# Where the softmax of two cross-attention layers is normalised: probabilities on GpSimd with sums by VectorE, in place of a second product on TensorE

### What is the reference?

```python
q_h = q_h * DK ** (-0.5)
scores = jnp.einsum('bhqd,bhkd->bhqk', q_h, k_h)
mask0 = memory_mask[:, None, :, :] == 0
scores = jnp.where(mask0, -jnp.inf, scores)
attn = jax.nn.softmax(scores, axis=-1)
attn = jnp.where(mask0, 0.0, attn)
ctx = jnp.einsum('bhqk,bhkd->bhqd', attn, v_h)
ctx = ctx.transpose(0, 2, 1, 3).reshape(b, t1, H * DK)
return ctx @ Wout + bout
```

### What does the change do?

The sums of the exponentials are taken by VectorE over the free dimension of `pr`, one reduction for each half; their reciprocals have 8 columns for each half. GpSimd multiplies `pr` in place by the reciprocal, before the transposes. The products with `unit` are gone, and what VectorE did with the denominators in `pyo` becomes a copy (or a product with one column). Scores, maximum and subtraction run three halves ahead in place of two, and the exponential two in place of one; on TensorE the input projection and the transpose of `x` change places between the two halves of a sequence. No semaphore between engines other than those named in the diff is new.

```diff
@@ tensor: turn, values, slot
-                    pe.wait_ge(s["exp_ready"], u.k + 1)
+                    pe.wait_ge(s["norm_ready"], u.k + 1)
...
                     for i in range(QH):
                         for q in range(NQ):
-                            mm(pyo[W4 * q:W4 * q + W4, 0:T], va[b.p][:, q, W4 * i:W4 * i + W4],
-                               prT[b.p][q][:, i * T:(i + 1) * T], start=i == 0, stop=i == QH - 1)
-                    for i in range(QH):
-                        for q in range(NQ):
-                            ins = mm(pyo[W4 * q:W4 * q + W4, 2 * T:3 * T], unit[:, W4 * i:W4 * i + W4],
+                            ins = mm(pyo[W4 * q:W4 * q + W4, 0:T], va[b.p][:, q, W4 * i:W4 * i + W4],
                                      prT[b.p][q][:, i * T:(i + 1) * T], start=i == 0, stop=i == QH - 1)
...
-                    if u.plus(2).real():
-                        scores(u.plus(2))
+                    if u.plus(3).real():
+                        scores(u.plus(3))
                     if u.real():
                         turn(u)
                     if u.h == 0:
-                        if u.seq.plus(2).real():
-                            project_in(u.seq.plus(2))
+                        if u.seq.plus(3).real():
+                            turn_x(u.seq.plus(3))
                         if last.real():
                             values(last)
                     else:
+                        if u.seq.plus(3).real():
+                            project_in(u.seq.plus(3))
                         if last.real():
                             project_out(last)
-                        if u.seq.plus(3).real():
-                            turn_x(u.seq.plus(3))
@@ scalar: slot (the copies of project_in and turn_x change places likewise)
-                    e1 = u.plus(1)
+                    e2 = u.plus(2)
...
@@ vector: slot
-                    a = u.plus(2)
+                    d, a = u.plus(1), u.plus(3)
...
-                        V.reciprocal(rden[:, :], pyo[:, 2 * T:3 * T]).then_inc(s["rden_ready"], 1)
-                        dve.wait_ge(s["rden_ready"], o.n + 1)
...
-                            V.tensor_tensor(cT[:, :], rden[:, :], pyo[:, 0:T], ALU.mult).then_inc(s["cT_ready"], 1)
+                            V.tensor_copy(cT[:, :], pyo[:, 0:T]).then_inc(s["cT_ready"], 1)
...
+                    if d.real():
+                        dve.wait_ge(s["exp_ready"], d.k + 1)
+                        V.tensor_reduce(den[d.p][d.h][:, :], pr[d.p][d.h][:, :, :], AX.X, ALU.add
+                                        ).then_inc(s["den_ready"], 1)
                     if a.real():
...                     (the maximum)
+                    if d.real():
+                        dve.wait_ge(s["den_ready"], d.k + 1)
+                        if due(d.k - 3):
+                            dve.wait_ge(s["norm_ready"], d.k - 3)
+                        V.reciprocal(rden[d.p][d.h][:, :], den[d.p][d.h][:, :]).then_inc(s["rden_ready"], 1)
...                     (the subtraction)
@@ gpsimd: slot
-                    if u.h == 1 and m.real():
+                    d = u.plus(1)
+                    if u.h == 0 and m.real():
...                     (kd; then va, as before in the slots with u.h == 1)
+                    if d.real():
+                        pool.wait_ge(s["rden_ready"], d.k + 1)
+                        P.tensor_tensor(pr[d.p][d.h][:, :, :], pr[d.p][d.h][:, :, :], bc(rden[d.p][d.h][:, :], 2, TC),
+                                        ALU.mult).then_inc(s["norm_ready"], 1)
```

More of the change, by code:

```diff
@@ L932, in cross_attention_layer @@
         top = [[A.sb(f"top{p}{h}", [128, H2]) for h in range(2)] for p in range(2)]
-        unit = A.sb("unit", [TC, QH * VSTEP])
-        rden = A.sb("rden", [128, T])
+        den = [[A.sb(f"den{p}{h}", [128, H2]) for h in range(2)] for p in range(2)]
+        rden = [[A.sb(f"rden{p}{h}", [128, H2]) for h in range(2)] for p in range(2)]
         pr = [[A.sb(f"pr{p}{h}", [128, H2, TC]) for h in range(2)] for p in range(2)]
@@ L943, in cross_attention_layer @@
             aggr ve_ready rstd xh_ready xb_ready t_mm xT_ready qkv_mm q_ready v_ready kd_ready s_mm
-            top_ready sub_ready exp_ready rden_ready unit_ready pt_mm prT_ready y_mm cT_ready
+            top_ready sub_ready exp_ready den_ready rden_ready norm_ready pt_mm prT_ready y_mm cT_ready
             o_mm x_ready stats out_of_ready va_zero""".split()}
@@ L1025, in values @@
                     pe.wait_ge(s["prT_ready"], NQ * (b.n + 1))
-                    if isinstance(b.n, int) and b.n == 0:
-                        pe.wait_ge(s["unit_ready"], 1)
                     pe.wait_ge(s["v_ready"], b.n + 1)
@@ L1071, in slot @@
                 def slot(u):
-                    e1 = u.plus(1)
-                    if e1.real():
-                        act.wait_ge(s["sub_ready"], e1.k + 1)
-                        buf = pr[e1.p][e1.h]
+                    e2 = u.plus(2)
+                    if e2.real():
+                        act.wait_ge(s["sub_ready"], e2.k + 1)
+                        buf = pr[e2.p][e2.h]
                         A_(buf[:, :, :], buf[:, :, :], ACT.Exp).then_inc(s["exp_ready"], 1)
@@ L1082, in slot @@
                             A_(prT[u.p][Q2 * u.h + e][:, :], pt[e][0:TC, :], ACT.Copy).then_inc(s["prT_ready"], 1)
-                    m, n = u.seq.plus(2), u.seq.plus(3)
-                    if u.h == 0 and m.real():
+                    m = u.seq.plus(3)
+                    if u.h == 1 and m.real():
                         act.wait_ge(s["qkv_mm"], m.n + 1)
@@ L1094, in slot @@
                         A_(v_raw[m.p][:, :], pqkv[0:TC, V0:X0], ACT.Copy).then_inc(s["q_ready"], 1)
-                    if u.h == 1 and n.real():
-                        act.wait_ge(s["t_mm"], n.n + 1)
+                    if u.h == 0 and m.real():
+                        act.wait_ge(s["t_mm"], m.n + 1)
+                        if due(m.n):
+                            act.wait_ge(s["qkv_mm"], m.n)
                         A_(xT[:, :], pqkv[:, X0:X0 + T], ACT.Copy).then_inc(s["xT_ready"], 1)
@@ L1123, in slot @@
                 def slot(u):
-                    a = u.plus(2)
-                    m, n, o = u.seq.plus(2), u.seq.plus(3), u.seq.plus(-1)
+                    d, a = u.plus(1), u.plus(3)
+                    m, n, o = u.seq.plus(2), u.seq.plus(4), u.seq.plus(-1)
                     if u.h == 1 and o.real():
@@ L1128, in slot @@
                         if due(o.n):
-                            dve.wait_ge(s["cT_ready"], o.n)
-                        V.reciprocal(rden[:, :], pyo[:, 2 * T:3 * T]).then_inc(s["rden_ready"], 1)
-                        dve.wait_ge(s["rden_ready"], o.n + 1)
-                        if due(o.n):
                             dve.wait_ge(s["o_mm"], o.n)
                         if full_mask:
-                            V.tensor_tensor(cT[:, :], rden[:, :], pyo[:, 0:T], ALU.mult).then_inc(s["cT_ready"], 1)
+                            V.tensor_copy(cT[:, :], pyo[:, 0:T]).then_inc(s["cT_ready"], 1)
                         else:
-                            V.scalar_tensor_tensor(cT[:, :], rden[:, :], some[:, bass.ds(o.n, 1)], pyo[:, 0:T],
-                                                   ALU.mult, ALU.mult).then_inc(s["cT_ready"], 1)
+                            V.tensor_scalar(cT[:, :], pyo[:, 0:T], some[:, bass.ds(o.n, 1)], None, ALU.mult
+                                            ).then_inc(s["cT_ready"], 1)
+                    if d.real():
+                        dve.wait_ge(s["exp_ready"], d.k + 1)
+                        V.tensor_reduce(den[d.p][d.h][:, :], pr[d.p][d.h][:, :, :], AX.X, ALU.add
+                                        ).then_inc(s["den_ready"], 1)
                     if a.real():
@@ L1152, in slot @@
                                         ALU.subtract).then_inc(s["sub_ready"], 1)
-                    if u.h == 0 and n.real():
+                    if u.h == 1 and n.real():
                         if isinstance(n.n, int) and n.n == EARLY:
@@ L1183, in _ @@
                     P.memset(va[p][:, :, :], 0.0).then_inc(s["va_zero"], 1)
-                P.memset(unit[:, :], 0.0).then_inc(s["va_zero"], 1)
                 pool.wait_ge(W.loaded, W.all())
-                pool.wait_ge(s["va_zero"], 3)
-                P.memset(unit[:, :].rearrange("p (i x) -> p i x", x=VSTEP)[:, :, 0:DKX], 1.0
-                         ).then_inc(s["unit_ready"], 1)
+                pool.wait_ge(s["va_zero"], 2)
                 def slot(u):
                     c, m, r = (u.seq.plus(k) for k in (1, 2, 4))
-                    if u.h == 1 and m.real():
+                    d = u.plus(1)
+                    if u.h == 0 and m.real():
                         if isinstance(m.n, int) and m.n == 0:
@@ L1207, in slot @@
                                         ALU.add).then_inc(s["v_ready"], 1)
-                    if u.h == 1 and r.real():
+                    if d.real():
```

(4 more changed lines are left out.)

### Where does the old version spend its time?

The page is one execution under the profiler, slowest core; times in us unless marked ns, Lnnn a source line. Parts: engine busy times, 40 slices in busy tenths (PEclk is TensorE's granted clock), DMA queues, the critical chain, the costliest instruction groups (busy, mean ns, idle before and its releaser), DMA issues. The chain is left out here.

```text
span 2448.3 us, 44194 instructions
## 1 busy us (share of the span) xinstructions
PE 2052.2 (84%) x13760; PEld 1281.7 (52%) x13760; DVE 1851.9 (76%) x2871; ACT 1408.7 (58%) x2582; POOL 1431.0 (58%) x1094
## 2 busy tenths in 40 slices
PE   3888888888888887799965685799999998998486
PEld 1333334333333332577744574466666666776476
DVE  5999999999999998477745242688888876777444
ACT  4666676666666663366643353466666664665254
POOL 4788878887878887233245354455555543332546
PEclk7999999999999999799978798899999998999588
DMA  4222222222222222200011221000000001000442
GB/s 121 75 76 74 72 75 75 71 73 72 75 69 74 74 74 60 72 12 12 8 53 43 83 75 54 9 9 9 9 9 9 7 1 58 12 12 13 141 146 72
DMA packets 104423, 130.71 MB, mean 53 GB/s; under 512 B 33668, under 2 KB 65718, under 8 KB 103632
## 3 DMA queue, kind: packets, MB, share of 16 engines
q1 hardware_dynamic: 95600, 111.19, 15.7%
q0 software_dynamic: 8192, 17.59, 2.0%
q10 hardware_dynamic: 512, 0.53, 0.1%
HBM read 111.16 MB, written 25.20 MB: 56 GB/s over the span
## 5 line engine op out<-in xcount | busy, mean ns | idle before, releaser
L829 POOL TENSOR_TENSOR m_hc<-m_h,m_cs 128x1024 f32<-128x1024 f32 x256 | 603.1, 2360 | 183.0 <-DVE m_h L739 166.5
L739 DVE TENSOR_TENSOR_SCAN m_h<-m_da,m_pdb 128x1024 f32<-128x1024 f32 x256 | 585.3, 2286 | 27.7 <-DVE m_pdb L711 3.9
L432 PE MATMUL m_py<-m_hc,ident 128*128 128x512 f32 x1024 | 506.1, 618 | 1.9 <-POOL m_hc L829 1.9
L614 ACT ACTIVATE m_da<-m_dt,m_aneg 128x508 f32<-128x508 f32 x512 | 331.9, 709 | 115.2 <-DVE m_h L739 102.4
L711 DVE TENSOR_TENSOR m_pdb<-m_du,m_pdb 128x1024 f32<-128x1024 f32 x256 | 309.2, 1208 | 26.2 <-PE m_pdb L419 17.0
L432 PEld LDWEIGHTS m_py<-m_hc,ident 128*128 128x128 f32 x1024 | 199.3, 197 | 222.0 <-issue 211.8
L1082 ACT ACTIVATE x_prT<-x_pt 77x512 f32<-77x512 f32 x256 | 138.1, 587 | 134.8 <-PE x_pt L984 134.1
L1198 POOL TENSOR_TENSOR x_kd<-x_kT,x_hm 128x308 f32<-128x308 f32 x64 | 45.2, 706 | 276.4 <-ACT x_v_raw L1094 276.4
L419 PE MATMUL m_pdb<-m_bcrow,m_sel 96*128 96x512 bf16 x256 | 101.6, 398 | 111.0 <-DVE m_h L739 111.0
L2077 POOL TENSOR_TENSOR d_r<-d_mean_sq,minus_half 128x20 f32<-128x20 f32 x32 | 113.6, 3551 | 134.5 <-DVE d_mean_sq L2048 134.5
L2069 POOL TENSOR_TENSOR d_pr<-d_pr,d_rden 128x512 f32<-128x512 f32 x128 | 130.6, 1041 | 49.4 <-DVE d_rden L1991 49.4
(11 more groups left out here) (308 smaller groups left out, 4484.0 us busy)
## 6 DMA issues: line engine op xcount, KB each, us to landing
m_cs<-crow SPq DMA_DIRECT2D x256, 256.0 KB, 3.1
f_row<-f_sorted SPq DMA_DIRECT2D x24, 400.0 KB
c_row<-c_sorted SPq DMA_DIRECT2D x40, 144.0 KB
d_back<-c_routed SPq DMA_DIRECT2D x32, 128.0 KB
f_sorted<-in_F_blank SPq DMA_DIRECT2D x9, 400.0 KB
cw_gud<-in_C_gud SPq DMA_DIRECT2D x1, 3456.0 KB
x<-in_x SPq DMA_DIRECT2D x8, 256.0 KB, 5.0
fw_w<-in_F_w SPq DMA_DIRECT2D x1, 2048.0 KB, 8.5
```

Of the source, the lines that this page charges most:

```text
L432: ins = mm(py[:, c, :], S.ident[:, :], hc[n % BUF][:, c, :], start=False, stop=n == NS - 1)
L614: A_(dst, src, ACT.Exp, scale=aneg[:, d, c, n:n + 1]).then_inc(s["da_ready"], 1)
L739: V.tensor_tensor_scan(h[n % BUF][:, way], da[n % BUF][:, d:d + CH * GT][:, way], pdb[:, b:b + 2, :].rearrange("p c t -> p (c t)")[:, way] ...
L829: P.tensor_tensor(hc[n % BUF][:, :, :], h[n % BUF][:, :].rearrange("p (c t) -> p c t", c=CH), bc(cs[n % BUF][:, :], 1, CH), ALU.mult).then ...
```

### How fast was the old version?

| what | value |
|---|---|
| median of three runs | 2447.15 us (2442.89 to 2455.66) |
| the profiled execution: own time | 2450.26 us |
| the profiled execution: span of the trace | 2448.3 us |
| PE / DVE / ACT / POOL busy over the whole span | 84% / 76% / 58% / 58% |
| mean granted TensorE clock over the span | 0.926 |
| first cross layer, roughly | 980 to 1262 us |
| second cross layer, roughly | 1990 to 2275 us |

### What was expected?

The limit was to pass from TensorE to VectorE, about 6.1 us a sequence: 0.55 us gained for each of 64 sequences, 35 us, less some 3 us in each layer, gives 29 us and 2418 us (range 2396 to 2446).

### What happened to the run time?

The edit cost 1.9% of the run time.

| | before | after |
|---|---|---|
| median, the two run side by side | 2449.0 us (10 runs) | 2494.49 us (10 runs) |
| ratio after to before | | 1.0189 (95% interval 1.0166 to 1.0212) |
| profiled execution: span | 2448.3 us | 2499.7 us |
| DVE / POOL busy over the span | 76% / 58% | 78% / 63% |
| mean granted TensorE clock over the span | 0.926 | 0.914 |

The change made the kernel 1.9% slower. To see where, take the tile `kd`, which GpSimd makes once for each sequence.

What follows compares the result with a forecast made beforehand.

Steps and rivals of the forecast that it cites:

- TensorE was the limit before: Full part of both cross layers: TensorE busy 97.79 of 100 us and 119.80 of 120 us, at clock 1.00.
- the new operations: Per sequence: two sums about 0.75 us each, two reciprocals 0.20 us (VectorE), two products about 1.25 us each (GpSimd).
- the sum: The whole forecast: about 6.1 us a sequence, 29 us gained over both layers, 2418 us.
- 6.67 us for a sequence before: Starting point in the first cross layer's full part: a stretch of 100 us holds 15 sequences.
- VectorE's work at 6.05 us: Per sequence: 5.14 us, less 1.0 us, plus 1.9 us of new work, making VectorE the new limit.
- The filling of the deeper pipeline: Loss in each layer for filling and draining the deeper pipeline, some 3 us, taken off the 35 us gain.
- GpSimd ... 4.6 us, no limit: GpSimd per sequence: two products of about 1.25 us on top of 2.1 us, 4.6 us, so not limiting.
- the scores now run a half further ahead, and that covers it: GpSimd's work between reciprocal and transposes lengthens the chain; scores running further ahead were to hide it; no separate cost.
- The prediction's way to a slower kernel: VectorE's in-order queue stalls on exponentials, scores, output projections: 6.9 us a sequence, about 2468 us; chance of slower 0.11.

### Why was the prediction wrong?

The forecast was 2418 us, 29 us faster; measured was 1.9% slower, 2494.49 against 2449.0 us. The main cause: GpSimd's new product blocks two `tensor_scalar` instructions of VectorE that go from SBUF to SBUF, `xh` and `out_of`, which end only after it where they start beside it. They take 643 and 618 ns in place of 338 and 196, and `out_of`, late at the end of VectorE's slot, then holds up TensorE's scores. With both faults removed the kernel took 2404.58 us, a ratio of 0.9837 to before.

**What held.** TensorE was the limit before, and the new operations were sized well: a sum took 782 ns (forecast 750), a small reciprocal 193 ns (200), a product on GpSimd 1215 ns (1250). With the two instructions moved ahead of the reciprocal that releases the product, and the mask made one sequence earlier, a sequence took 5.99 us in the full stretch of the first layer (forecast 6.1) and the gain was 40 us (forecast 29). So the sum was a good forecast of the change without its two faults, but in part by luck.

It took 6.67 us for a sequence before (15 in 100 us), where the starts of `kd` are 6.79 us apart. It put VectorE's work at 6.05 us and made VectorE the limit. With both faults removed VectorE was busy 94.83 of 100 us, 5.68 us of a sequence, and TensorE 97.22, so a passing of the limit to VectorE is not shown. The filling of the deeper pipeline, put with the draining at 3 us in each layer, does show in that kernel: by the starts of `kd`, the first four periods took 2.5 us longer than before in the first layer and 4.2 us in the second. In the change as it stands they took 0.5 and 2.2 us longer, a small part of the 51 us lost.

**The first step that failed: "GpSimd ... 4.6 us, no limit".** As a sum of busy time it is right (GpSimd was busy 57.85 of 100 us), but it treats GpSimd and VectorE as independent. The prediction read GpSimd's cost from its own rows alone and took every other VectorE instruction over unchanged. In the trace, `xh` and `out_of` end 0.06 to 0.08 us after GpSimd's product whenever they start beside it. VectorE's large operations are not lengthened: the subtraction, which reads PSUM, takes 800 ns beside the product and 799 ns before the change. The sum over `pr` takes 782 ns in the changed kernel, where it mostly runs beside none, and 784 ns with the product held back until `xh` or `out_of` is done, where 124 of the 128 sums run at least in part beside one. A third `tensor_scalar`, which reads PSUM, takes 0.35 us wholly beside that product and 0.34 us behind it in the changed kernel.

The Trainium skill states this as a rule: by "SBUF — State Buffer", section "Who interferes with whom", VectorE and GpSimd share a pair of SBUF ports, a `tensor_scalar` with its data in SBUF can run in a mode that needs that pair, whichever engine comes first holds it for its whole instruction, and a `tensor_reduce` never contends. The trace agrees where it bears on this: 0.338 against 0.643 us for `xh`, an end just behind the product's, and sums that keep their length beside a product. GpSimd's product always came first here; the other order no run here shows.

**The second step that failed: "the scores now run a half further ahead, and that covers it".** The scores did, but the mask tile they need did not: `out_of` was made two slots ahead of its scores and is now made one ahead, as the last thing in VectorE's slot. Its scores then start late, and the next maximum on VectorE waits for those scores. TensorE waited for `out_of` 71.7 us in all, up to 1.8 us at a time; before the change it never did. The diff leaves those lines alone, and the prediction does not name the tile.

**How much each is worth.** The ratios to before, with the mask late or early, and with the two instructions beside the product or not:

| | mask as in the change | mask one sequence earlier |
|---|---|---|
| beside the product | 1.0189 | 0.9977 |
| not beside it | 0.9914 (product cut to one key); 1.000 (whole product, held back) | 0.9837 |

In shares of 2449 us, bringing the mask forward gained 0.0212, 52 us. Ending the overlap gained 46 us with the whole product held back, which makes the transposes wait, and 67 us with the product cut to one key of 77, which leaves the other probabilities unnormalised. Both together gained 86 us. Each ratio is known to within 4 to 7 us. So either repair alone takes back the loss, and among the kernels that keep the whole product only the one with both is faster than before by more than 0.3%. The gains do not add up. The likely reason, argued and not measured, is that both faults lie in one loop: `out_of`, then scores, then maximum. A stretched `out_of` would lengthen that loop by its 0.42 us and starve TensorE of as much.

**The clock.** TensorE, idle for about a fifth of the time, was granted half its clock (1.2 of 2.4 GHz) in stretches that return about every 30 us (0.58 over one window of 7.2 us, 1.00 in the next), and in those it was the limit again. With products that nothing uses put in its waiting time, the clock stayed at 1.00 and the kernel took 2474.44 us, 14 to 20 us less. The prediction had no term for this. It follows from the waiting: the clock also stayed at 1.00, in the full stretches of both layers, in every run that shortened the wait.

**The other side.** The prediction's way to a slower kernel, VectorE's queue stalling until a sequence takes 6.9 us, pointed the right way, but by another mechanism, stalls on exponentials, scores and projections. VectorE's waits for scores, values and the output projection came to 9.8 of 100 us, part of them in the stretches at half the clock; none for exponentials is listed. And it was too small: a sequence took 7.55 us in the first layer and 7.66 us in the second.

Left open: the loss that the blocking causes with the mask left late is only bounded, between about 46 and 67 us, because both ways tried of ending it also moved or shortened the product. Open too is whether TensorE or VectorE limits the kernel once both faults are removed.

### What carries over to other kernels?

When work moves to GpSimd, list the VectorE instructions that will run beside it and ask of each whether it is, like the two here, a `tensor_scalar` from SBUF to SBUF. Such instructions belong where the moved work is not running, here between the maximum and the reciprocal that lets GpSimd go. When a stage is moved ahead in a pipeline, follow each of its operands back, those too whose lines the diff leaves alone, and move them as far.

### What did the hardware show that was not expected?

- An instruction of VectorE can double or triple in length without any change to it: `out_of` took 196 ns before, 618 ns beside GpSimd's product, and 194 ns again when that product was held back until it was done.
- More work on TensorE made the kernel faster: 16 products in each sequence whose results nothing uses took the kernel from 2494.49 to 2474.44 us, with the granted clock at 1.00 in place of 0.86 from 1060 to 1160 us.
- The granted clock fell with waits for `out_of` of at most 1.8 us on TensorE, in the full stretches of the changed kernel alone. With the mask earlier it stayed at 1.00, though TensorE was still idle for 13 of 100 us.
